# One norm, one copy of it; routing in groups of 7 and 1 tiles; each expert's count loaded at its condition

**Profiler page.** The page is one execution under the profiler, slowest core; times in us unless marked ns, Lnnn a source line. Parts: engine busy times, 40 slices in busy tenths (PEclk is TensorE's granted clock), DMA queues, the critical chain, the costliest instruction groups (busy, mean ns, idle before and its releaser), DMA issues.

```text
span 529.1 us, 7543 instructions
## 1 busy us (share of the span) xinstructions
PE 458.1 (87%) x2992; PEld 370.1 (70%) x2992; DVE 309.6 (59%) x561; ACT 197.1 (37%) x328; POOL 100.1 (19%) x81
## 2 busy tenths in 40 slices
PE   1979999989999989982099999999999999999920
PEld 1557787766666655552098898979898998979810
DVE  3778986899569776657115445363636253363613
ACT  3332525343243431112025355444646252464600
POOL 0244571044412335404100000000000000000033
PEclk9998999999999999995579999999999999999975
DMA  8854171000040057003799697979899694700027
GB/s 269 232 158 123 38 221 49 1 1 1 1 143 16 1 197 280 1 2 92 243 386 370 223 373 257 360 268 356 305 333 342 206 368 168 286 2 25 0 79 243
DMA packets 46571, 92.88 MB, mean 176 GB/s; under 512 B 3134, under 2 KB 3838, under 8 KB 46531
## 3 DMA queue, kind: packets, MB, share of 16 engines
q1 hardware_dynamic: 42053, 84.08, 46.8%
q0 software_dynamic: 1280, 3.93, 2.6%
q10 hardware_dynamic: 3198, 4.30, 2.6%
HBM read 82.84 MB, written 9.46 MB: 174 GB/s over the span
## 4 chain that ended last, share of the span: by engine, by line
PE 80%; DVE 8%; issue 4%; DMA 3%; POOL 3%; ACT 1%; ACTq 0%; SPq 0%; POOLq 0%; DVEq 0%
PE ps_p L786 38%; PE ps_t L786 17%; PE ps_x L786 13%; PE ps_s L786 5%; PE ps_o L786 4%; POOL rows L437 1%; DVE stats L569 1%; DMA rows<-eo_rows,src_idx 1%; PE ps_x L819 1%; POOL xs_rows L428 1%; PE ps_s L925 1%; DVE ebuf L635 1%; DMA cst<-in_consts 1%; DMA xrow<-xs_rows 1%; DVE rows L723 1%
## 5 line engine op out<-in xcount | busy, mean ns | idle before, releaser
L582 DVE TENSOR_TENSOR wout_lo<-ring,wout_hi 128x512 fp32r<-128x512 f32 x128 | 84.3, 689 | 46.3 <-ACT wout_hi L535 45.8
L535 ACT ACTIVATE wout_hi<-ring 128x512 fp32r<-128x512 f32 x128 | 78.5, 626 | 55.7 <-issue 50.9
L786 PE MATMUL ps_x<-xTe,ring 128*128 128x150 f32 x512 | 71.3, 298 | 5.7 <-issue 5.7
L786 PEld LDWEIGHTS ps_x<-xTe,ring 128*128 128x128 f32 x512 | 68.7, 195 | 7.7 <-issue 7.5
L786 PE MATMUL ps_p<-xTe,ring 128*128 128x150 f32 x512 | 68.1, 290 | 0.0
L786 PEld LDWEIGHTS ps_p<-xTe,ring 128*128 128x128 f32 x512 | 66.5, 189 | 0.0
L437 POOL DMA_INDIRECT rows<-eo_rows,src_idx x8 | 8.6, 1069 | 259.1 <-DMA eo_rows<-eorest 256.9
L582 DVE TENSOR_TENSOR hm_lo<-hmT,hm_hi 128x512 fp32r<-128x512 f32 x32 | 22.1, 690 | 57.2 <-ACT hm_hi L539 57.2
L786 PE MATMUL ps_t<-wout_hi,hm_hi 128*128 128x512 f32 x128 | 51.6, 403 | 0.0
L786 PE MATMUL ps_t<-wout_lo,hm_hi 128*128 128x512 f32 x128 | 49.9, 390 | 0.0
L786 PE MATMUL ps_t<-wout_hi,hm_lo 128*128 128x512 f32 x128 | 49.9, 390 | 0.0
(11 more groups left out here) (136 smaller groups left out, 758.8 us busy)
## 6 DMA issues: line engine op xcount, KB each, us to landing
ring<-in_wi SPq DMA_DIRECT2D x32, 1024.0 KB, 13.2
ring<-in_wout SPq DMA_DIRECT2D x32, 1024.0 KB, 11.6
xt<-in_x SPq DMA_DIRECT2D x8, 480.0 KB, 4.3
xs_rows<-h SPq DMA_DIRECT2D x10, 300.0 KB
raw<-in_w_tok SPq DMA_DIRECT2D x2, 1024.0 KB, 8.4
eo_rows<-eorow ACTq DMA_DIRECT2D x8, 256.0 KB
out<-h SPq DMA_DIRECT2D x8, 240.0 KB, 3.1
xrow<-xs_rows ACTq DMA_DIRECT2D x6, 300.0 KB, 7.5
```

The costliest lines, as they stand in the source:

```text
L535: nc.scalar.activation(wouts[0][:, n % WB], ring[s][:, n % 4], ACT.Copy).then_inc(wo_hi, 1)
L582: return nc.vector.tensor_tensor(lo, src, hi.bitcast(F32), ALU.subtract)
L786: return nc.tensor.matmul(o, a, b, start=first, stop=last, **kw)
```

**Timings so far.**

| what | us |
|---|---|
| median of three runs (lowest, highest) | 531.85 (531.45, 533.48) |
| the profiled execution, its own time | 530.89 |
| its span in the profile | 529.1 |
| TensorE busy in the span | 458.1 |
| VectorE busy | 309.6 |
| ScalarE busy | 197.1 |
| GpSimd busy | 100.1 |

**Computes.**

```python
h = tok(x)                                   # 960 tokens, 512 channels
h = h + attn(layernorm(h))
t = layernorm(h)
logits = t @ gate_weight.T                   # 8 experts
top1 = argmax(logits); ranks = cumsum(one_hot(top1), axis=0) - 1
mask = one_hot(top1) * (ranks < C)           # C = 150 slots
dispatch = tokens of t, put into slot (expert, rank)
hmid = gelu(einsum('ech,ehi->eci', dispatch, wi))     # 512 -> 2048
eout = einsum('eci,eih->ech', hmid, wo)               # 2048 -> 512
h = h + softmax(logits)[top1] * (eout row of the token's slot, 0 if dropped)
```

**Modification.**

`t_norm` writes straight into `rows`, which `t_turn` and `send` both read; `tn` and the step `row` are gone. The groups are tiles 0 to 6 and tile 7, with new places in the list. The counts of the experts are no longer loaded into TensorE's registers together ahead of the first expert, but one at each condition.

```diff
-GROUPS = ((0, 6), (6, NT))
+GROUPS = ((0, 7), (7, NT))
...
-ROUTE_AT = (338.1, 386.3)
+ROUTE_AT = (350.0, 386.3)
 ROUTE = {"pick": 0, "rank": 20.0, "place": 25.8}
-SEND, SEND_EACH = (25.3, 25.3), 0.1
+SEND, SEND_EACH = (32.0, 25.9), 0.1
...
             at = ROUTE_AT[g] + SEND[g] + SEND_EACH * (t - first)
-            order += [(at, "row", t), (at + 0.1, "send", t)]
+            order += [(at, "send", t)]
...
                     pool.wait_ge(idx_rdy, g + 1)
-                    pool.wait_ge(rows_rdy, i + 1)
+                    pool.wait_ge(t_norm, i + 1)
...
                 elif step == "t_norm":
-                    if i >= 1:
-                        dve.wait_ge(tT_ps, i)
-                    normed(3, i, tn[:], h2[:, i]).then_inc(t_norm, 1)
+                    if i == 0:
+                        dve.wait_ge(aT_ps, NT)
+                    normed(3, i, rows[:, i], h2[:, i]).then_inc(t_norm, 1)
...
-                elif step == "row":
-
-                    if i == 0:
-                        dve.wait_ge(aT_ps, NT)
-                    nc.vector.tensor_scalar(rows[:, i], h2[:, i], mv[:, 3, i, 0:1], rstd[:, 3, i:i + 1],
-                                            ALU.subtract, ALU.mult).then_inc(rows_rdy, 1)
...
-                        ins = nc.tensor.transpose(ps_t[:, k * TT:(k + 1) * TT], tn[:, k * P:(k + 1) * P], ident[0:TT, 0:TT])
+                        ins = nc.tensor.transpose(ps_t[:, k * TT:(k + 1) * TT], rows[:, i, k * P:(k + 1) * P], ident[0:TT, 0:TT])
...
-                with pe.If(tokens[e] > P):
+                if e == 0:
+                    pe.wait_ge(counts_rdy, 1)
+                tokens = pe.value_load(counts[0:1, e:e + 1], min_val=0, max_val=TOKENS)
+                with pe.If(tokens > P):
                     for n in range(BLOCKS):
...
             slots_turned(0, 0)
-            pe.wait_ge(counts_rdy, 1)
-            tokens = [pe.value_load(counts[0:1, e:e + 1], min_val=0, max_val=TOKENS) for e in range(E)]
             for e in range(E):
                 expert(e)
```

More of the change, by code:

```diff
@@ L214, in audio_tower @@
         anT = halves("anT", [P, KC, HT])
-        tn = place("tn", [TT, C])
         stage_at = at[0]
@@ L276, in audio_tower @@
             "r_diff", "r_exp", "src_rdy", "r_oh", "r_ps", "idx_rdy"))
-        rows_rdy, counts_rdy, rank_read = sem("rows_rdy"), sem("counts_rdy"), sem("rank_read")
+        counts_rdy, rank_read = sem("counts_rdy"), sem("rank_read")
         rowT_ps, rowT_sb, hm_ps, g_sb, hm_hi, hm_lo, eo_rdy, o_rdy = (sem(n) for n in (
```

**Forecast.** VectorE until the first slots, GpSimd with its eight sends, then TensorE from the first expert on were taken to set the end. The terms -3.4 + 0.3 + 2.5 = -0.6 us gave 531.2 us, between 529.2 and 533.6.

**Outcome.** New time over old: 1.0098, so slower.

The changed kernel takes 537.70 us (median of 8 runs, 535.04 to 539.56) against 532.06 us before (8 runs): a ratio of 1.0098, 95% interval 1.0074 to 1.0121. It is slower, and outside the range. In a second comparison, on another occasion, it took 536.01 us against 531.58: 1.0072 (1.0046 to 1.0098).

The account below looks back on a forecast made before the run.

Parts of the forecast that it names:

- No change within half a per cent: Whole kernel: time stays within 0.5% of the kernel before, chance 0.61, against 0.23 faster and 0.16 slower.
- The norms and the groups: VectorE before the first slots: second norm writings (2.28 us) go, the pick of seven tiles replaces them; landing moves +0.3 us.
- The eight sends: GpSimd, after the first slots: the sends keep their pace, so the landing moves by +0.3 us.
- the slots of the group of one: Routing of the last tile: this group is ready some 5 us before its send.
- The stretch ahead of the first expert: TensorE, after the slots' transposed values are ready: the 3.44 us loading eight counts is removed, -3.4 us.
- what comes back at the conditions, +2.5 us: TensorE, one load of about 0.5 us per expert: three in full, five at 0.2 us, the queue hiding something.
- The way to slower: TensorE's conditions: no load hidden, each nearer 1 us, eight cost 8 us, 536.5 us; slower by over 0.5% had chance 0.16.

**Why the prediction was wrong.**

No change within half a per cent was forecast, 531.2 us, between 529.2 and 533.6; measured were 537.7 us, 1.0% slower.

*The main cause.* Moving the eight loads of the counts to the conditions took 24 instructions out of the code ahead of the first expert, and put three back at each condition. TensorE's jump over expert 0's conditional matmuls was then reached before the fetch of the code that it waits for had begun: the branch took 3.35 us in place of 1.75 us, and the gap of TensorE grew from 0.65 to 3.1 us. In the second of two traces of the changed kernel, and in that of the kernel before with the loads alone moved, the same befell expert 6 (a gap of 3.15 and 2.84 us in place of 0.30 us). In these two traces one such gap each had 32 matmuls at a lower clock behind it (6.00 in place of 4.33 us). The number that shows that the place of the code decides: with 24 idle instructions put where TensorE waits for the scatter anyway, and the loads left at the conditions, the changed kernel fell from 536.0 to 529.7 us.

*The norms and the groups.* The prediction laid 0.3 us on the way to the slots, because the pick of seven tiles takes the place of the second writings. That held. From the residual of the last tile to the end of the first group's slots passed 7.2 us in place of 6.8 us, and to the landing of the last send 20.2 us in place of 19.9 us. With the eight loads put back together ahead of the first expert, and the rest of the change kept, the kernel took 531.98 us against 531.67 us before, a difference that cannot be told from none. The eight sends kept their pace of one in 1.3 us, and the slots of the group of one were ready 5.4 us ahead of its send, where some 5 us were said.

*The stretch ahead of the first expert.* Of the 3.44 us in which the eight counts were loaded, 3.4 us were to go, and 3.3 us went (3.44 to 0.14 us). The first 32 matmuls behind it ran in part at the lower clock either way (granted clock 0.61 and 0.64) and took 7.01 in place of 6.66 us. That is not put down to the change: they took 5.8 to 7.0 us over the eight traces, and 6.73 us in the second of the changed kernel.

*The step that failed: what comes back at the conditions, +2.5 us.* The prediction took the gap of 0.65 us behind expert 0 as a fixed cost of the condition, to which a load of 0.5 us adds in full; it put three of the eight loads in full and five at 0.2 us. The load was sized about rightly: its three instructions take 0.30, 0.15 and 0.02 us, and from its start to the branch pass 0.65 us, 0.86 us at expert 0. But the gap is what is left of the wait for the code, which ends 2.3 to 2.8 us after its fetch began, and it depends on where the branch stands in the code. Nothing in the sum stood for that. In the first trace of the changed kernel (an execution of 535.04 us, the fastest of its eight) +4.3 us came back: 2.5, 0.75 and 0.9 us at the gaps behind experts 0, 2 and 6, and 0.2 us at experts 1 and 3. In the second (536.77 us) it was about 8.2 us: 2.4, 1.1 and 2.9 us at the gaps, 1.7 us by the clock behind the last, and 0.2 us at experts 1 and 3. That is about what the median asks for: 5.6 us slower, with 3.3 us saved ahead and 0.3 us lost in the routing, needs some 8.6 us, or 8.3 us if the first matmuls lose 0.35 us as in the first trace.

*The loads themselves.* With the code at a better place, loads at the conditions cost next to nothing. The kernel before, with each count loaded at its condition and all eight loaded besides in the wait for the scatter, took 528.4 us; the changed kernel with the loads in that wait alone took 529.1 us.

*The way to slower.* The prediction gave 536.5 us for loads of 1 us each, exposed at all eight conditions (by its own terms 531.85 - 3.4 + 0.3 + 8 is 536.75 us). That this is near the measured time is luck: from a load's start to its branch passed 0.65 us, 0.86 us once, and five of the eight conditions gained 0.13 us or nothing.

*What had been in the trace.* In the kernel before, TensorE jumps behind experts 1 and 3 too, with no gap; that two of five jumps were free said that the gap is not the price of a jump. The fetches show the difference. Behind experts 0, 2 and 6 a fetch began 0.6 to 1.15 us ahead of the branch, and the branch took 1.4 to 1.75 us. Behind experts 1 and 3 the last fetch had begun 11.7 to 12.0 us ahead, and the branch took 0.3 us. The length of the jump is not the difference. The Trainium skill ("Runtime: NRT & Kernel Launch", Instruction fetch mechanics) gives 256 instructions to a block. By that figure the 29 fetches are 7424 instructions, an estimate; the trace has 2992 matmuls and 2992 weight loads, and with five jumps over a conditional part of 128 matmuls and 128 weight loads that makes 7264, so the trace agrees. Each jump, the free ones too, then goes a whole block further.

*What stays open.* What starts a fetch was not found, only that it began 0.3 to 1.8 us ahead of the branches of experts 0, 2 and 6 in the kernels where none of them was over 2 us, and 0.7 to 1.1 us behind each branch of over 3 us. Why expert 6 is on either side from run to run was not tried; its branch lies at most 3 instructions nearer than before, so the 21 instructions of expert 0 do not explain it, though 24 idle ones removed it in the one trace of that kernel. Nor was code of the same length as the changed kernel's tried without loads at the conditions, so that place and load may both be needed. The 8.2 us were seen in one trace, not in each run.

**What to carry to other kernels.**

Where an engine jumps over code, look at its branches in its own queue, not only at its gaps: here each branch of 0.8 to 3.6 us ended 2.3 to 2.8 us after a fetch of code began, and 24 idle instructions far ahead of it were worth 6.4 us, more than the edit itself was forecast to bring. Before an edit that moves instructions is judged, run it once with as many idle instructions put back in a wait of that engine. And try small instructions of an engine's own queue where the engine waits for something else: here eight loads took 3.3 us more ahead of the first expert than in the wait for the scatter, and moving them there gained 2.8 us.

**What was not expected of the hardware.**

- A taken jump cost TensorE between 0 and 3.2 us, and 24 idle instructions ahead moved that behind expert 0 from 3.1 to 0.6 us. Fetch to end of branch was 2.3 to 2.8 us behind experts 0, 2 and 6, with DMA rings idle or at 322 GB/s.
- A gap of 3.1 to 3.2 us did not always bring the lower clock: behind expert 0 the 32 matmuls took 4.33 us in both traces of the changed kernel (granted clock 1.00, the level of 2.4 GHz) and 6.00 us in the kernel before with the loads alone moved (0.64 over 4 us of it); behind expert 6 in the second trace of the changed kernel they took 6.00 us (0.72). What decides between the two was not found.
- The same load took 0.30 us between matmuls and 0.95 to 0.97 us (median of eight) in TensorE's wait for the scatter, at no cost there. The reason is open.
- Up to the last residual, executions differed by up to 2.7 us. The constants landed 4.1 to 5.2 us after their issue, and near 195 us a gap of 1.7 us was in some followed by a stretch at lower clock. In the first trace of the changed kernel (stretch, busy us and instructions of TensorE, its weight loads, VectorE, ScalarE and GpSimd, then granted clock, DMA share, GB/s):

```profile
195.00:199.00 4.00, 3.81 (x6) 1.88 (x7) 2.53 (x4) 1.85 (x3) 0.00 (x0) 0.57 1.04 393
```

  The kernel before has 1.00 there. The lower clock also occurred in the changed kernel with the loads put back together (0.60), with the loads alone moved (0.61) and in the kernel of 528.4 us (0.57), so a single pair of traces must be compared from a common event on.
